# A cross-attention and feed-forward tail ordered by ticks, with softmax denominators as a TensorE product

**Trace summary.** How to read it: one execution, slowest core, us unless ns; L and a number is a source line. 1 busy time by engine, 2 the same in 40 slices (tenths; PEclk the granted TensorE clock), 3 DMA queues, 4 the chain that set the end, 5 groups by cost and what they waited for, 6 DMA issues and landing times. The chain is left out here.

```text
span 1943.6 us, 27184 instructions
## 1 busy us (share of the span) xinstructions
PE 1635.3 (84%) x9161; PEld 1070.1 (55%) x9162; DVE 987.2 (51%) x1810; ACT 770.2 (40%) x1436; POOL 502.0 (26%) x524
## 2 busy tenths in 40 slices
PE   1799999999999999999999822399999963566768
PEld 0466666666666666666666521266666642344535
DVE  4365556555655565556556552022222235567665
ACT  1355545554555455545554310122222222243444
POOL 1133333333333333333333213200000014434230
PEclk9999999999999999999999955699999985787989
DMA  4100000000000000000000181333333340001000
GB/s 154 30 1 12 12 1 12 12 12 1 12 12 12 2 11 12 12 1 12 11 4 1 33 314 43 95 108 113 112 102 108 112 137 28 11 11 33 1 11 22
DMA packets 66368, 84.80 MB, mean 44 GB/s; under 512 B 7468, under 2 KB 56536, under 8 KB 66264
## 3 DMA queue, kind: packets, MB, share of 16 engines
q1 hardware_dynamic: 63192, 75.02, 12.0%
q0 software_dynamic: 3072, 8.39, 1.3%
HBM read 66.62 MB, written 16.78 MB: 43 GB/s over the span
## 5 line engine op out<-in xcount | busy, mean ns | idle before, releaser
L590 DVE TENSOR_SCALAR_CACHE_REDUCE at_probs<-ps,at_ctx_nmx 128x1024 f32<-128x1024 f32 x256 | 318.5, 1281 | 301.6 <-PE ps L380 301.6
L357 POOL TENSOR_SCALAR at_probs<-at_probs,at_rden 128x1088 f32<-128x1088 f32 x256 | 296.7, 1172 | 164.2 <-DVE at_rden L598 164.2
L532 ACT ACTIVATE at_pt<-ps 128x512 f32<-128x512 f32 x256 | 138.9, 595 | 487.1 <-PE ps L394 487.1
L525 ACT ACTIVATE at_probs<-at_probs,at_nmx 128x1088 f32<-128x1088 f32 x256 | 306.4, 1202 | 7.2 <-DVE at_probs L590 6.8
L394 PEld LDWEIGHTS ps<-ident,at_probs 128*128 128x128 f32 x2048 | 227.1, 141 | 119.1 <-issue 66.1
L394 PE MATMUL ps<-ident,at_probs 128*128 128x128 f32 x2048 | 272.8, 276 | 2.4 <-ACT at_pt L532 2.4
L380 PE MATMUL ps<-at_k_nat,at_q_nat 64*128 64x512 f32 x1024 | 254.4, 615 | 5.8 <-issue 2.6
L415 PE MATMUL ps<-at_pt,at_v_tok 128*64 128x256 f32 x2048 | 249.1, 385 | 0.0
L604 DVE COPY at_pt<-ps 128x512 f32<-128x512 f32 x256 | 164.5, 684 | 48.5 <-PE ps L394 48.5
L415 PEld LDWEIGHTS ps<-at_pt,at_v_tok 128*64 128x64 f32 x2048 | 135.8, 136 | 95.0 <-issue 37.7
L352 POOL COPY at_probs<-at_s_ctx 128x128 f32<-128x128 f32 x128 | 37.0, 289 | 541.5 <-PE ps L400 396.0
(11 more groups left out here) (215 smaller groups left out, 1999.9 us busy)
## 6 DMA issues: line engine op xcount, KB each, us to landing
ex_b1r<-in_L_ffn_b SPq DMA_DIRECT2D x40, 512.0 KB, 3.8
ex_w<-in_L_ffn_w SPq DMA_DIRECT2D x16, 1024.0 KB, 12.8
slot_rows<-zero SPq DMA_DIRECT2D x1, 5120.0 KB, 16.6
ex_rows<-slot_rows SPq DMA_DIRECT2D x40, 128.0 KB, 2.2
ex_b2r<-in_L_ffn_b SPq DMA_DIRECT2D x40, 128.0 KB, 2.9
slot_results<-ex_y SPq DMA_DIRECT2D x40, 128.0 KB, 2.7
at_w_pair<-in_L_xattn_Wkv SPq DMA_DIRECT2D x32, 128.0 KB, 2.4
x_sb<-in_x SPq DMA_DIRECT2D x1, 2048.0 KB, 9.3
```

The costliest lines, as they stand in the source:

```text
L357: nc.gpsimd.tensor_scalar(cols, cols, rden[:, g % SLOTS, h:h + 1], 1.0, ALU.mult, ALU.mult).then_inc(normed, 1)
L525: nc.scalar.activation(cols, cols, ACT.Exp, bias=nmx[:, s, h:h + 1], scale=-1.0, accum_out=den[:, s, h:h + 1]).then_inc(exp_done, 1)
L532: nc.scalar.activation(pt[:, (m // 2) % 2, 0, 4 * i:4 * i + 4, (m % 2) * P:(m % 2) * P + P], ps[:, TB + i, :].rearrange("p (c q) -> p c q" ...
L590: nc.vector.tensor_scalar(probs[:, s, token_cols(h)], psf[:, 1024 * h:1024 * h + TOK], -1.0, ctx_nmx[:, t // 4, c:c + 1], ALU.mult, ALU.mi ...
```

**Timings so far.**

| what | value |
|---|---|
| time, median of 3 runs | 1945.9 us (1945.09 to 1946.17) |
| profiled execution, its own time | 1945.53 us |
| profiled execution, span | 1943.6 us |
| TensorE (PE) busy in the span | 1635.3 us (84%) |
| VectorE (DVE) busy | 987.2 us (51%) |
| ScalarE (ACT) busy | 770.2 us (40%) |
| GpSimd (POOL) busy | 502.0 us (26%) |
| first gather of the tail | 1588.8 us |
| VectorE's maximum of 16 columns with zero (L1414), mean of one | 174 ns |
| TensorE's granted clock, 1620 to 1660 us | 0.58 of full speed |
| TensorE's granted clock, 1820 to 1860 us | 0.94 of full speed |

**Reference program.**

```python
def softmax1(attn):
    padded = jnp.pad(attn, ((0, 0), (0, 0), (0, 0), (0, 1)))
    return jax.nn.softmax(padded, axis=-1)[..., :-1]
# _L1_xattn_ref: 16 heads of 16, 64 context rows per batch
q = (x @ Wq).reshape(B, N, H, d).transpose(0, 2, 1, 3)
kv = (context @ Wkv).reshape(B, M, 2, H, d)
...
attn = jnp.einsum('bhnd,bhmd->bhnm', q, k) * scale
attn = jnp.where(mask[:, None, :, :], neg, attn)
attn = softmax1(attn)
out = jnp.einsum('bhnm,bhmd->bhnd', attn, v)
return out.transpose(0, 2, 1, 3).reshape(B, N, C) @ Wproj + bproj
# _L1_ffn_ref: 1024 hidden units
hidden = jnp.einsum('bsd,df->bsf', x, W1) + b1
q = hidden + (jnp.cos(theta) * w_real + jnp.sin(theta) * w_imag) * (w_imag * jnp.sin(theta + hidden * 0.1)) * 0.1
return jnp.einsum('bsf,fd->bsd', jax.nn.relu(q), W2) + b2
```

**Modification.** The common step count gives way to a table, `PLAN`: for each kind of work a first tick, a distance and a count, from which each engine draws the order of its instructions; ticks order the work of one engine and are no times. Banks 0 to 3 become two pairs that all attention work takes in turn. The exponentials are transposed without being normalised. The denominators come from a product of the transposed exponentials with blocks of ones, plus a product that adds the extra term of each head; VectorE takes their reciprocal over 512 columns and multiplies while it evicts the values. The sum, its reciprocal per tile and GpSimd's normalising go. `turns` and `mixed` have 8 slots in place of 4, the result is stored in 8 parts in place of 4, later weights are loaded after the first gathers, and part of VectorE's preparation moves behind group 0's first normalisation.

```diff
-    NBUF, FS = 8, 4
-    SB, TB, HB, YB = 0, 2, 4, 6
-    FIRST, LAST = -8, 8 * (G - 1) + 19
+    NBUF, FS, FW = 8, 8, 4
+    HB, YB = 4, 6
...
+    PLAN = {
+        "gather": (-57, 20, 4), "pow2": (4, 0, 1), "pow3": (177, 0, 1), "shift": (94, 0, 4), "badd": (34, 0, 1),
+        "b2add": (191, 0, 1), "comb": (-97, 9, 4), "agg2": (-61, 0, 1), "nb": (-55, 0, 1), "min": (-18, 6, 4),
+        "top": (-17, 8, 4), "ptd": (7, 5, 4), "div": (51, 1, 2), "addat": (69, 5, 2), "st3": (72, 2, 4), "agg3": (85, 0, 1),
+        "stage3": (91, 0, 1), "whole": (119, 13, 8), "frac": (121, 14, 8), "mix": (130, 13, 8), "add2": (267, 1, 2),
+        "stage2": (-47, 0, 1), "h2t": (-36, 0, 1), "qt": (-27, 0, 1), "exp": (-2, 6, 4), "pta": (9, 6, 4),
+        "eout": (25, 0, 1), "h3t": (104, 0, 1), "u": (117, 13, 8), "sin": (128, 13, 8), "relu": (134, 14, 8),
+        "turn2": (-26, 0, 1), "projq": (-17, 0, 2), "sc": (-16, 13, 4), "T": (28, 4, 4), "eT": (46, 0, 1), "val": (59, 7, 2),
+        "po": (81, 1, 2), "turn3": (118, 0, 1), "hid": (133, 12, 8), "sec": (183, 13, 8),
+    }
+    ATTENTION, FEED = (0, 110, 226, 345), (0, 119, 238, 352)
+    FEED_KINDS = ("hid", "u", "whole", "frac", "sin", "mix", "relu", "sec", "add2")
+
+    def tick(kind, g, i):
+        return (FEED if kind in FEED_KINDS else ATTENTION)[g] + PLAN[kind][0] + i * PLAN[kind][1]
+
+    TICKS = sorted({tick(k, g, i) for k in PLAN for g in range(G) for i in range(PLAN[k][2])})
...
+    USES = [(kind, g, i) for s in TICKS for kind in ("turn2", "projq", "sc", "T", "eT", "val", "po", "turn3")
+            for g, i in due(kind, s) if (kind, i) not in (("projq", 1), ("val", 0), ("po", 1))]
+    PLACE = {u: n for n, u in enumerate(USES)}
+
+    def bank(kind, g, i=0):
+        if (kind, i) == ("val", 0):
+            kind = "eT"
+        return 2 * (PLACE[(kind, g, i)] % 2)
...
+            for n in range(2 * G):
+                sp.wait_ge(y_added, n + 1)
+                sp.dma_start(rows[:, 2 * n:2 * n + 2, :], x_sb[:, 2 * n:2 * n + 2, :]).then_inc(stored, 16)
+            sp.wait_ge(stored, 32 * G)
...
-            def normalise(g, j):
-                pool.wait_ge(summed, 4 * g + j + 1)
-                nc.gpsimd.tensor_tensor(score[:, j], score[:, j], den[:, j, :].unsqueeze(2).to_broadcast([P, HEADS, CTX]),
-                                        ALU.mult).then_inc(normed, 1)
...
+            def pair_free(kind, g, i=0):
+                n = PLACE[(kind, g, i)]
+                if n < 2:
+                    return
+                kind, g, i = USES[n - 2]
+                if kind == "turn2":
+                    pe.wait_ge(out2, g + 1)
+                elif kind == "projq":
+                    pe.wait_ge(q_out, g + 1)
+                elif kind == "sc":
+                    pe.wait_ge(s_min, 4 * g + i + 1)
+                elif kind == "T":
+                    pe.wait_ge(t_act, 4 * g + i + 1)
+                    pe.wait_ge(t_dve, 4 * g + i + 1)
+                elif kind == "eT":
+                    pe.wait_ge(o_out, 2 * g + 1)
+                elif kind == "val":
+                    pe.wait_ge(o_out, 2 * g + 2)
+                elif kind == "po":
+                    pe.wait_ge(p_added, 2 * g + 2)
+                else:
+                    pe.wait_ge(out3, g + 1)
...
             def turn(g, j):
-                n = 4 * g + j
-                pe.wait_ge(normed, n + 1)
-                wait(pe, t_act, n)
-                wait(pe, t_dve, n)
-                wait(pe, out3, g)
+                pe.wait_ge(exped, 4 * g + j + 1)
+                pair_free("T", g, j)
                 for k in range(8):
-                    mm = nc.tensor.transpose(ps[:, TB + k // 4, (k % 4) * P:(k % 4) * P + P],
+                    mm = nc.tensor.transpose(ps[:, bank("T", g, j) + k // 4, (k % 4) * P:(k % 4) * P + P],
                                              score[:, j, 2 * k:2 * k + 2, :].rearrange("p h k -> p (h k)"), ident[:])
                 mm.then_inc(t_done, 1)
...
+            def turn_pad(g):
+                pe.wait_ge(e_top, 4 * g + 4)
+                pair_free("eT", g)
+                for j in range(4):
+                    mm = nc.tensor.transpose(ps[:, bank("eT", g) + 1, j * P:(j + 1) * P],
+                                             pad[:, g % 2, j, :, :].rearrange("p i h -> p (i h)"), ident[:])
+                mm.then_inc(e_turned, 1)
+
+            def values(g, m):
+                if m == 0:
+                    if g == 0:
+                        pe.wait_ge(v_ready, 2 * BATCH)
+                        pe.wait_ge(const, 15)
+                    pe.wait_ge(t_act, 4 * g + 4)
+                    pe.wait_ge(t_dve, 4 * g + 4)
+                    pe.wait_ge(e_out, g + 1)
+                else:
+                    pair_free("val", g, 1)
+                at = bank("val", g, m)
+                nc.tensor.matmul(ps[:, at, :], pad_map[:, m, :, :, :].rearrange("p r h d -> p (r h d)"), pad_t[:, :],
+                                 start=True, stop=False, skip_group_check=True)
+                for c in range(4):
+                    k = 4 * (c // 2) + 2 * m + c % 2
+                    nc.tensor.matmul(ps[32 * c:32 * c + 32, at, :], ones_bd[:, :], pt[:, k, :], start=False, stop=True,
+                                     skip_group_check=True)
+                for c in range(4):
+                    k = 4 * (c // 2) + 2 * m + c % 2
+                    mm = nc.tensor.matmul(ps[32 * c:32 * c + 32, at + 1, :], v_bd[:, g // 2, 4 * m + c, :], pt[:, k, :],
+                                          start=True, stop=True)
                 mm.then_inc(o_done, 1)
...
+                for g, j in due("exp", s):
+                    n = 4 * g + j
+                    if n == 0:
+                        act.wait_ge(const, 4)
+                    act.wait_ge(s_top, 2 * n + 2)
+                    wait(act, e_turned, g - 1)
+                    A(pad[:, g % 2, j, j, 0:HEADS], top[:, j, :], ACT.Exp, scale=-0.25).then_inc(e_top, 1)
+                    act.wait_ge(shifted, n + 1)
+                    A(score[:, j], score[:, j], ACT.Exp, scale=0.25).then_inc(exped, 1)
...
+                for g, _ in due("eout", s):
+                    act.wait_ge(e_turned, g + 1)
+                    wait(act, o_done, 2 * g)
+                    A(pad_t[:, :], ps[:, bank("eT", g) + 1, :], ACT.Copy).then_inc(e_out, 1)
...
+            def largest(g, j):
+                n = 4 * g + j
                 dve.wait_ge(s_min, n + 1)
                 wait(dve, e_top, n - 3)
-                V.tensor_reduce(top[:, j, :], sc, AX.X, ALU.max).then_inc(s_top, 1)
+                V.tensor_reduce(top[:, j, :], score[:, j], AX.X, ALU.max).then_inc(s_top, 1)
                 dve.wait_ge(s_top, 2 * n + 1)
                 V.tensor_scalar(top[:, j, :], top[:, j, :], 0.0, None, ALU.max).then_inc(s_top, 1)
 
-            def total(g, j):
-                n = 4 * g + j
-                dve.wait_ge(exped, n + 1)
-                wait(dve, normed, n - 3)
-                V.tensor_reduce(den[:, j, :], score[:, j], AX.X, ALU.add).then_inc(d_step, 1)
-                dve.wait_ge(e_top, n + 1)
-                dve.wait_ge(d_step, 2 * n + 1)
-                V.tensor_tensor(den[:, j, :], den[:, j, :], etop[:, j, :], ALU.add).then_inc(d_step, 1)
-                dve.wait_ge(d_step, 2 * n + 2)
-                V.reciprocal(den[:, j, :], den[:, j, :]).then_inc(summed, 1)
...
+                for g, m in due("div", s):
+                    dve.wait_ge(o_done, 2 * g + m + 1)
+                    wait(dve, p_done, 2 * g)
+                    at = bank("val", g, m)
+                    wait(dve, o_out, 2 * g + m)
+                    V.reciprocal(rden[:, :], ps[:, at, :]).then_inc(inverse, 1)
+                    dve.wait_ge(inverse, 2 * g + m + 1)
+                    V.tensor_tensor(ot[:, m, :], ps[:, at + 1, :], rden[:, :], ALU.mult).then_inc(o_out, 1)
...
+                for g, f in due("whole", s):
+                    dve.wait_ge(u_done, FC * g + f + 1)
+                    wait(dve, f_done, FC * g + f + 1 - FW)
+                    V.tensor_scalar(whole[:, f % FW, :], turns[:, f % FS, :], ROUND, ROUND, ALU.add, ALU.subtract).then_inc(k_done, 1)
```

More of the change, by code:

```diff
@@ L1055, in tail @@
             "added", "stats2", "agg2", "pow2", "nb_done", "normal2", "turned2", "out2", "biased"))
[L1056 to L1059, removed]
+        q_done, q_out, s_done, s_min, s_top, shifted, exped, e_top, e_turned, e_out = (sem(n) for n in (
+            "q_done", "q_out", "s_done", "s_min", "s_top", "shifted", "exped", "e_top", "e_turned", "e_out"))
+        t_done, t_act, t_dve, o_done, inverse, o_out, p_done, p_added = (sem(n) for n in (
+            "t_done", "t_act", "t_dve", "o_done", "inverse", "o_out", "p_done", "p_added"))
         stats3, agg3, pow3, normal3, turned3, out3, biased2 = (sem(n) for n in (
@@ L1104, in shift @@
                                         ALU.subtract).then_inc(shifted, 1)
-            def normalise(g, j):
```

(185 more changed lines are left out.)

165 lines of the change are left out of this document (46 added, 119 removed).

**Forecast.** The prediction took the order of work to bound the tail's pipeline, with TensorE's busy time as floor: 1945.9 less 18 (group 0's attention) less 30 (three steady groups), last group unchanged, gives 1898 us, range 1870 to 1928.

**Effect.** Change in run time: -4.2%.

The changed kernel took 1864.45 us (median, 1862.7 to 1866.8) against 1945.63 us in the same session: a ratio of 0.9584 (95% interval 0.9567 to 0.9600), 81 us less. The profiled execution took 1864.47 us, its span is 1862.7 us, and TensorE is busy in 88% of it (84% before).

The account below looks back on a forecast made before the run.

Parts of the forecast that it names:

- The order of the work bounds this stretch: Tail's feed-forward pipeline of four groups, 73 us each: neither TensorE (about 56 us busy) nor VectorE (53) is full; order bounds.
- A floor of 56 + 5 = 61 us a group, so 62 to 64: Steady pipelined groups: TensorE's 56 us busy plus 5 us new work; about 10 us saved in each of three groups.
- About 5 us a group added on TensorE: Tail, per group: products with ones 2.4 us, plus two wide products and four transposes, together about 5 us of TensorE.
- One reciprocal over 512 columns about 3 us: VectorE's new division, estimated at 5 ns a column; two divisions a group near 8 us against 10 removed.
- 15 to 20 us saved in group 0's attention: Start of tail, nothing overlapping: four tiles times 4.4 us less 8 us of division, plus minima and maxima back to back.
- The way to a slower kernel: Two shared PSUM pairs in fixed order: one late eviction stops TensorE; groups stay 73 us plus 5, about 1966 us; slower 0.07.

**Why the prediction had the direction right and the size too small.**

The main cause of the 81 us is the new order of the instructions on the engines, which lets TensorE go on where it had waited, for the most part for VectorE. With the old order alone put back the kernel took 1939.3 us, 75 us more; with the denominators put back as sums per tile and the new order kept, 1881.3 us; with both put back, 1919.2 us. So the order by itself was worth 38 us under the old sums and 75 under the new denominators, and either way it is the largest part: from the kernel before, the rest of the change gave 26 us, the order 38 and the product with ones 17. TensorE's idle time in the tail fell by 76 us with the whole change, from 127.4 to 51.2; along the same three steps it was 107.7, 79.9 and 51.2, so not all of that is the order. (In the run at 1939.3 us the divisions stand in the old order ahead of the next group's normalisation, a place that had to be chosen; the run at 1919.2 us has none.)

Point by point:

- "The order of the work bounds this stretch." Right, and shown: nothing but the order, and the PSUM pair that each use draws from it, differs between 1864.5 and 1939.3 us.
- "A floor of 56 + 5 = 61 us a group, so 62 to 64." This is the step that failed. The 56 us came from one stretch of 40 us, the fullest of five, in which TensorE was busy 30.77 us (77%). Over the whole pipelined stretch of the kernel before it was busy 150.72 of 219.10 us (69%), which is 50.2 us a group, and part of that at a low clock. The forecast kept the 56 us and added the new work. The groups came out at 52.4 us each, 48.4 of them busy: as an estimate, 50.2 us scaled from a granted clock of 0.85 to the 0.96 measured after are 44.4, and with 4.8 of new work 49.3. So about half of the 12.6 us between 61 and 48.4 is the stretch that was picked, and the rest mostly the clock. The forecast gave three groups 30 us, they gave 62.
- "About 5 us a group added on TensorE." Right: 19.3 us in four groups. It was paid for by the clock. The same hidden products took 66.9 us before and 61.4 after, the tile transposes 28.3 and 19.1, the scores 23.8 and 17.3, the queries 20.2 and 16.9. The output projection went the other way, from 14.5 to 23.1 us, since it now follows a wait for the division. Over all the work that both kernels do it is 19.4 us less, with the granted clock of the stretch at 0.96 in place of 0.85. The prediction named this and allowed it next to nothing. The Trainium skill, "TensorE: Matmul & The Clock Gate", section "What's actually happening", has two states of that clock, 1.2 and 2.4 GHz, by how busy TensorE has been; the direction agrees.
- "One reciprocal over 512 columns about 3 us." Right: 3.35 us.
- "15 to 20 us saved in group 0's attention." The size was right (19.8 us), and that was in part luck. It was added up from four tiles at 4.4 us less of chain, less 8 us of division, and an unpriced rest for minima and maxima issued back to back. With the sums per tile put back under the new order, the first hidden product starts at 1670.9 us, only 3.4 us later, where 9.6 were allowed; with the old order too, at 1680.7. So some 10 us of it are the order, 3.4 the denominators, and the remaining 6.5 what else changed, which the sum did not have.
- The way to a slower kernel, one late eviction stopping everything through two shared pairs, did not come about. The pairs were a gain: with each kind of work held to one pair the kernel took 1894.7 us, 30 us more. Its mechanism exists, though: with VectorE's evictions of the transposed tiles moved 7 to 13 ticks later in its order, and nothing else, TensorE waited 13.4 us for them in place of 1.4 and the kernel took 1878.7 us.

What the order consists of was tried at two places. The late evictions above cost 14 us. Issuing the second feed-forward product two slices after its hidden product, where the change has four, cost 29 us: 12.8 us of waiting for the relu, and 11.7 us for result banks that VectorE emptied at its unchanged place. The prediction had not spoken of this depth at all. How the order's 38 to 75 us divide among such places stays open; putting the order of a single engine back was not tried, nor the new order with the banks, slots and loading of before.

The product with ones is not a gain in itself. Under the old order it raised TensorE's busy time from 222.1 to 243.4 us and left its idle time at 107, and the kernel became 20 us slower. Under the new order it cut the idle time from 79.9 to 51.2 us for 12 us more work, and gained 17 us.

**What to carry to other kernels.**

Where engines take their work in fixed orders and none is full, read which eviction the bottleneck waits for and what stands ahead of it in the other engine's order; moving it adds no work and can be worth more than taking work away, though a step that is moved on one engine alone can come to wait for another. Take the floor of a pipeline from the busy time of a whole period, and ask how much of that was run at a low clock. Work moved onto the bottleneck engine to shorten a chain pays only once the order lets that engine use the time; judge the two together.

**What the runs showed of the hardware.**

TensorE paid for an idle stretch after it had ended. In the changed kernel the same 16 projection products were run once per group, after different lengths of waiting for the division; three of the four:

```profile
1695.22 6.36 PE L1293 MATMUL ps<-tl_wp,tl_ot 128*128 128x256 f32 x16 [3.58 <-DVE tl_ot L1524]
...
1752.97 6.50 PE L1293 MATMUL ps<-tl_wp,tl_ot 128*128 128x256 f32 x16 [3.90 <-DVE tl_ot L1524]
...
1808.18 3.72 PE L1293 MATMUL ps<-tl_wp,tl_ot 128*128 128x256 f32 x16 [1.22 <-DVE tl_ot L1524]
```

After 5.71 (group 0), 3.58 and 3.90 us of idling they took 6.47, 6.36 and 6.50 us, at a granted clock of 0.56 to 0.58, so for the most part at the lower of the two levels, 1.2 GHz. After 1.22 us they took 3.72, at 1.00, the 2.4 GHz level. So the division's wait cost 3.9 + 2.8 us in the third group, and in all four 14.4 us of idling and 8.2 us of slower products.

The reciprocal on VectorE is dear per column: 253 ns for 16 columns in SBUF and 3352 ns for 512 out of PSUM, some 6.2 ns for each further column, where the multiplication of 512 columns took 691 ns. The Trainium skill, "VectorE: DVE Perf Modes", section "First, the fixed hardware budget", says that a reciprocal is an iterated division; a ratio of 4.9 agrees with that, though no run here shows the steps of the division.

An operation of VectorE with two inputs in SBUF lasted longer where GpSimd was already at work on SBUF. In the kernel before, the subtraction after the rounding took 0.69 us in 25 of its 32 runs and 2.27 us in the other seven, and in each of these seven GpSimd's subtraction on the scores had begun 0.3 us earlier. One pair of them, VectorE's first:

```profile
1703.46 2.27 DVE L1472 TENSOR_TENSOR tl_turns<-tl_turns,tl_whole 128x512 f32<-128x512 f32 x1
```

```profile
1703.17 2.01 POOL L1103 TENSOR_TENSOR tl_score<-tl_score,tl_top 128x1024 f32<-128x1024 f32 x1 [1.26 <-DVE tl_top L1414]
```

That cost VectorE 7 x 1.58 = 11 us. In the changed kernel the same operation took 686 ns on average and 695 at most. There GpSimd's operation overlapped it six times too, but began 0.16 to 0.35 us behind it, and VectorE's kept its time. The order sets this: with the old order and without GpSimd's normalising the operation took 1096 ns on average, with the new order and the normalising 865.
